# Scores moved forward around an output projection, a half query product moved back, and the last down products split

## The diff under test

Three parts. (1) Half of the second query product of batch 0, which stood ahead of the first scores, stands behind the third value product; the bank plan follows. For two of the four query tiles ACT makes the first masked half, the plain copy and the second masked half in this order, where it made the copy last; DVE makes each low half as soon as its inputs are there, and PE waits for all three copies by the bank's own semaphore. (2) The scores of unit 11 come directly behind the output projection of batch 0, ahead of the weighings of unit 9; unit 10 has no scores of its own, so the weighings of units 9 and 10 follow each other. (3) The last down products (chunks 4 and 5) are taken apart: the two products that read only the high part of chunk 4 wait for ACT's high copy alone, the other three for the low part as before. At the end of batch 1 the two high ones of tile 0 stand ahead of the middle chunks of tile 1, and those of tile 1 behind the rest of tile 0. The number of products is the same.

```diff
--- before.py
+++ after.py
@@ -41,7 +41,9 @@
 DOWN_RUN = FC // 2
 V_TILES = {(0, 0): (0,), (0, 1): (1,), (0, 2): (2, 3), (1, 0): (0, 1), (1, 1): (2,), (1, 2): (3,)}
 WARM_UP = 8
+MASKED_BY_ACT = ((0, 0), (1, 1))
 X2T_UNIT = 2 * UNITS - 2
+PROJECTION_UNIT = UNITS + 1
 
 HIGH_LOW = ("high", "low")
 HL_PAIRS = ((0, 0), (0, 1), (1, 0))
@@ -105,13 +107,13 @@
         b, s = divmod(n, STEPS)
         return [(("pv", b, s // (2 * KT)), [6 + s // (2 * KT)])] if s % (2 * KT) == 0 else []
 
-    jobs += [(("q", 0, 1), [5])] + scores_of(0)
-    jobs += [(("v", 0, 2), [4])]
+    jobs += scores_of(0)
+    jobs += [(("v", 0, 2), [4]), (("q", 0, 1), [5])]
     for u in range(B * UNITS):
-        if u + 1 < B * UNITS:
+        if u + 1 < B * UNITS and u != PROJECTION_UNIT + 1:
             jobs += scores_of(u + 1)
-        if u == UNITS + 1:
-            jobs += [(("delta", 0), [7])]
+        if u == PROJECTION_UNIT:
+            jobs += [(("delta", 0), [7])] + scores_of(u + 2)
         if u == X2T_UNIT:
             jobs += [(("x2t", 0), [2])]
         for n in weighed_in(u):
@@ -227,6 +229,7 @@
         x1_ready, x1b_ready, x2_ready = per_batch("x1_ready"), per_batch("x1b_ready"), per_batch("x2_ready")
         k_high_ready = sem("k_high_ready")
         q_high_ready = [[sem(f"q_high_ready{b}{c}") for c in range(DC)] for b in range(B)]
+        q_copied = [[sem(f"q_copied{b}{c}") for c in range(DC)] for b in range(B)]
         bias_halves = sem("bias_halves")
         q_low_ready = sem("q_low_ready")
         w_gated_ready = sem("w_gated_ready")
@@ -419,16 +422,20 @@
                 nc.scalar.activation(q_sb[:, c, :], ps[:, bank("q", b, c), 0:S], ACT.Identity,
                                      bias=col[:, C_BQ + c:C_BQ + c + 1]).then_inc(*take("q", b, c))
 
-            def take_q_high(b, c):
+            def take_and_mask_q(b, c):
                 act.wait_ge(*filled("q", b, c))
                 act.wait_ge(bias_halves, 1)
                 if b > 0:
                     act.wait_ge(*filled("scores", b - 1, 2 * KT * (c + 1) - 1))
-                for half in range(2):
-                    ins = nc.scalar.activation(q_hl[0][:, half, c, :], ps[:, bank("q", b, c), 0:S], ACT.Identity,
-                                               scale=col[:, C_HALF + half:C_HALF + half + 1],
-                                               bias=bq_half[:, half, c:c + 1])
-                ins.then_inc(q_high_ready[b][c], 1)
+                    act.wait_ge(q_low_ready, DC * (b - 1) + c + 1)
+                def high(half):
+                    return nc.scalar.activation(q_hl[0][:, half, c, :], ps[:, bank("q", b, c), 0:S], ACT.Identity,
+                                                scale=col[:, C_HALF + half:C_HALF + half + 1],
+                                                bias=bq_half[:, half, c:c + 1])
+                high(0)
+                nc.scalar.activation(q_sb[:, c, :], ps[:, bank("q", b, c), 0:S], ACT.Identity,
+                                     bias=col[:, C_BQ + c:C_BQ + c + 1]).then_inc(q_copied[b][c], 1)
+                high(1).then_inc(*take("q", b, c))
             def take_aq(b):
                 act.wait_ge(*filled("aq", b))
                 for c in range(DC):
@@ -532,8 +539,7 @@
             take_x1_t(0)
             square_norms(1, 0)
             gate_high(1)
-            take_q_high(0, 0)
-            take_q(0, 0)
+            take_and_mask_q(0, 0)
             square_norms(1, 1)
             gate_negative(1)
 
@@ -570,8 +576,7 @@
                         take_q(1, 0)
                         down_negative(0)
                     if b == 0 and s == 15:
-                        take_q_high(1, 1)
-                        take_q(1, 1)
+                        take_and_mask_q(1, 1)
                     if b == 1 and s == STEPS - 1:
                         x2_high(0)
 
@@ -752,9 +757,13 @@
                                                   col[:, C_HALF + half:C_HALF + half + 1], None, ALU.mult)
                 ins.then_inc(q_high_ready[b][c], 1)
             def split_q_low(b, c):
-                dve.wait_ge(q_high_ready[b][c], 1)
-                dve.wait_ge(*taken("q", b, c))
                 for half in range(2):
+                    if (b, c) not in MASKED_BY_ACT:
+                        dve.wait_ge(q_high_ready[b][c], 1)
+                    elif half == 0:
+                        dve.wait_ge(q_copied[b][c], 1)
+                    else:
+                        dve.wait_ge(*taken("q", b, c))
                     ins = nc.vector.scalar_tensor_tensor(out=q_hl[1][:, half, c, :], in0=q_sb[:, c, :],
                                                          scalar=col[:, C_HALF + half:C_HALF + half + 1],
                                                          in1=q_hl[0][:, half, c, :], op0=ALU.mult, op1=ALU.subtract)
@@ -1158,7 +1167,10 @@
                 begin("scores", b, 2 * w)
                 if w % KT == 0:
                     pe.wait_ge(*taken("k", b, c))
-                    pe.wait_ge(q_high_ready[b][c], 1)
+                    if (b, c) in MASKED_BY_ACT:
+                        pe.wait_ge(*taken("q", b, c))
+                    else:
+                        pe.wait_ge(q_high_ready[b][c], 1)
                 keys = slice(T * b + P * kt, T * b + P * (kt + 1))
                 def product(n, half):
                     u, v = SCORE_PAIRS[n]
@@ -1220,10 +1232,11 @@
                     "y": y_proj, "k": k_proj, "v": v_proj, "q": q_proj}
             def unit(u):
                 b, w = divmod(u, UNITS)
-                if u + 1 < B * UNITS:
+                if u + 1 < B * UNITS and u != PROJECTION_UNIT + 1:
                     scores(*divmod(u + 1, UNITS))
-                if u == UNITS + 1:
+                if u == PROJECTION_UNIT:
                     out_proj(0, ("delta", 0), range(TT))
+                    scores(*divmod(u + 2, UNITS))
                 if u == X2T_UNIT:
                     transposes(("x2t", 0), x2, x2_ready[0], 2)
                 for n in weighed_in(u):
@@ -1236,9 +1249,9 @@
                     q_proj(0, 1, [1])
                 for job, _ in side_jobs(b, w):
                     side[job[0]](*job[1:])
-            q_proj(0, 1, [0])
             scores(0, 0)
             first_v(2)
+            q_proj(0, 1, [0])
             pe.wait_ge(loaded["wo"], 16)
             for u in range(B * UNITS):
                 unit(u)
@@ -1256,18 +1269,25 @@
                 if chunks[0] == 0:
                     begin("down", b, t)
                 pe.wait_ge(hidden_low_ready, b * (FC // 2) + chunks[-1] // 2 + 1)
-                split_product(ps[:, bank("down", b, t), 0:D], [f for f in chunks if f < UC],
+                split_product(ps[:, bank("down", b, t), 0:D], chunks,
                               lambda u, f: hidden_hl[u][:, f, P * t:P * (t + 1)],
                               lambda w, f: down_hl[w][:, f, :], first=(chunks[0] == 0), end=False)
-                if chunks[-1] == UC:
-                    for w in range(2):
-                        last = nc.tensor.matmul(ps[:, bank("down", b, t), 0:D], hidden_hl[0][:, UC, P * t:P * (t + 1)],
-                                                down_hl[w][:, UC, :], start=False, stop=(w == 1))
-                    last.then_inc(*full("down", b, t))
+            def last_product(b, t, f, u, w, stop=False):
+                return nc.tensor.matmul(ps[:, bank("down", b, t), 0:D], hidden_hl[u][:, f, P * t:P * (t + 1)],
+                                        down_hl[w][:, f, :], start=False, stop=stop)
+            def down_last_high(b, t):
+                pe.wait_ge(hidden_high_ready, (b + 1) * (FC // 2))
+                last_product(b, t, UC - 1, 0, 0)
+                last_product(b, t, UC - 1, 0, 1)
+            def down_last_rest(b, t):
+                pe.wait_ge(hidden_low_ready, (b + 1) * (FC // 2))
+                last_product(b, t, UC - 1, 1, 0)
+                last_product(b, t, UC, 0, 0)
+                last_product(b, t, UC, 0, 1, stop=True).then_inc(*full("down", b, t))
             pe.wait_ge(gate_low_ready, 16)
             pe.wait_ge(up_low_ready, 16)
             pe.wait_ge(*taken("x2t", 0))
-            first_chunks, next_chunks, last_chunks = (range(f, f + 2) for f in range(0, FC, 2))
+            first_chunks, next_chunks = (range(f, f + 2) for f in range(0, UC - 1, 2))
             inner("gate", gate_hl, 0, 0)
             inner("up", up_hl, 0, 0)
             out_proj(1, ("delta", 1), range(TT))
@@ -1282,8 +1302,10 @@
             down(0, 0, next_chunks)
             down(0, 1, next_chunks)
             transposes(("x2t", 1), x2, x2_ready[1], 2)
-            down(0, 0, last_chunks)
-            down(0, 1, last_chunks)
+            for t in range(TT):
+                down_last_high(0, t)
+            for t in range(TT):
+                down_last_rest(0, t)
             pe.wait_ge(*taken("x2t", 1))
             inner("gate", gate_hl, 1, 0)
             inner("gate", gate_hl, 1, 1)
@@ -1294,9 +1316,11 @@
```

(6 more changed lines are left out.)

## The program it belongs to

```python
# cross-attention, per head of 16 features
scores = jnp.clip(jnp.einsum('bhsd,bhtd->bhst', q, k) / 4, -50.0, 50.0)   # masked columns: -50
probs = softmax(scores)
ctx = jnp.einsum('bhst,bhtd->bhsd', probs, v)
delta = layernorm(rs * (ctx @ Wo.T + bo)) * ln_gamma + ln_beta
x = layernorm(x + delta)
# feed-forward
g = (x @ gate_w.T) * gate_s
u = (x @ up_w.T) * up_s
x = layernorm(x + ((silu(g) * u) @ down_w.T) * down_s)
```

## The kernel as it stood

| what | before |
|---|---|
| time, median of 3 runs | 111.12 us (110.45 to 111.26) |
| the profiled execution's own time | 110.22 us |
| its span | 108.4 us |
| PE busy | 101.2 us, 93% |
| PE weight loads busy | 70.2 us, 65% |
| DVE busy | 87.2 us, 80% |
| ACT busy | 75.6 us, 70% |
| POOL busy | 26.3 us, 24% |
| exponentials on ACT | 32 of mean 1114 ns, 33.5 us |
| clips on DVE | 32 of mean 698 ns, 21.8 us |
| granted PE clock | 9 tenths or more in all 40 slices |

### Profiler output for the unedited kernel

The page is one execution under the profiler, slowest core; times in us unless marked ns, Lnnn a source line. Parts: engine busy times, 40 slices in busy tenths (PEclk is TensorE's granted clock), DMA queues, the critical chain, the costliest instruction groups (busy, mean ns, idle before and its releaser), DMA issues. The chain is left out here.

```text
span 108.4 us, 2264 instructions
## 1 busy us (share of the span) xinstructions
PE 101.2 (93%) x842; PEld 70.2 (65%) x842; DVE 87.2 (80%) x215; ACT 75.6 (70%) x116; POOL 26.3 (24%) x42
## 2 busy tenths in 40 slices
PE   6999999999989999999999999998999999999920
PEld 6846467757655655775553744543789998999820
DVE  0747995995888999999899997998979997546481
ACT  3324989959988979898899939999763432534720
POOL 5005932844508000470300030120032030200000
PEclk9999999999999999999999999999999999999999
DMA  3999999999933960069270000000007000020002
GB/s 86 295 288 331 299 409 407 302 321 234 237 48 60 210 126 0 0 121 187 36 145 0 6 0 0 0 0 6 3 0 145 0 6 0 0 97 0 6 0 97
DMA packets 8202, 12.22 MB, mean 113 GB/s; under 512 B 896, under 2 KB 5376, under 8 KB 8192
## 3 DMA queue, kind: packets, MB, share of 16 engines
q1 hardware_dynamic: 6336, 8.13, 23.3%
q0 software_dynamic: 1424, 3.80, 18.9%
q10 hardware_dynamic: 432, 0.15, 0.5%
HBM read 7.75 MB, written 0.52 MB: 76 GB/s over the span
## 5 line engine op out<-in xcount | busy, mean ns | idle before, releaser
L549 ACT ACTIVATE weights<-ps,mask_bias 128x1024 f32<-128x1024 f32 x32 | 33.5, 1114 | 4.5 <-PE ps L1170 4.3
L861 DVE TENSOR_SCALAR weights<-weights 128x1024 f32<-128x1024 f32 x32 | 21.8, 698 | 2.7 <-ACT weights L549 2.4
L1196 PE MATMUL ps<-weights,v_sb 128*17 128x256 f32 x256 | 17.2, 382 | 0.4 <-DVE weights L861 0.4
L341 POOL TENSOR_TENSOR rstd<-var_eps,power 128x2 f32<-128x2 f32 x8 | 7.2, 900 | 35.4 <-DVE var_eps L629 35.4
L1196 PEld LDWEIGHTS ps<-weights,v_sb 128*17 128x17 f32 x256 | 5.6, 96 | 9.9 <-issue 3.6
L1170 PE MATMUL ps<-q_high,k_high 32*128 32x512 f32 x64 | 9.3, 494 | 0.6 <-ACT weights L549 0.6
L509 ACT ACTIVATE hidden_high<-silu 128x512 fp32r<-128x512 f32 x6 | 3.8, 631 | 7.5 <-DVE silu L927 5.2
L588 ACT ACTIVATE silu<-ps,col 128x256 f32<-128x256 f32 (+1 forms) x12 | 5.0, 466 | 5.5 <-PE ps L1034 5.5
L1170 PEld LDWEIGHTS ps<-q_high,k_high 32*128 32x128 f32 x64 | 3.9, 181 | 6.6 <-issue 5.2
L1074 PE MATMUL ps<-w_in_sb,z_t 128*128 128x512 f32 x16 | 7.6, 599 | 0.0
L1170 PE MATMUL ps<-q_high,k_low 32*128 32x512 f32 x64 | 7.6, 395 | 0.0
(11 more groups left out here) (168 smaller groups left out, 252.8 us busy)
## 6 DMA issues: line engine op xcount, KB each, us to landing
ctx_sb<-ctx_t SPq DMA_DIRECT2D x2, 512.0 KB, 6.8
w_in_sb<-w_in SPq DMA_DIRECT2D x3, 256.0 KB, 3.4
gate_sb<-gate_t SPq DMA_DIRECT2D x1, 768.0 KB, 10.2
down_sb<-down_t SPq DMA_DIRECT2D x1, 768.0 KB, 18.0
gate_low<-gate_sb POOLq DMA_DIRECT2D x1, 768.0 KB, 6.9
down_low<-down_sb POOLq DMA_DIRECT2D x2, 384.0 KB, 3.9
row<-rows SPq DMA_DIRECT2D x1, 640.0 KB, 8.9
up_sb<-up_t SPq DMA_DIRECT2D x1, 640.0 KB, 12.6
```

Of the source, the lines that this page charges most:

```text
L341: nc.gpsimd.tensor_tensor(rstd[:, b, :], var_eps[:, b, :], power[:, 0:TT], ALU.pow).then_inc(rstd_ready, 1)
L549: nc.scalar.activation(weights[:, (e - 1) % NE], ps[:, k0:k0 + 2, :].rearrange("p a (h s) -> p (a h) s", h=2), ACT.Exp, scale=SCORE_SCALE, ...
L861: nc.vector.tensor_scalar(w, w, E_HIGH, E_LOW, ALU.min, ALU.max).then_inc(clipped, 1)
L1196: last = nc.tensor.matmul(ps[32 * j:32 * j + HD + 1, bank("pv", b, c), S * half:S * (half + 1)], v_sb[:, b * KT + kt, (2 * c + half) * HG ...
```

## A guess before measuring

It took ACT's waits for scores, then a run of ten exponentials, and PE's wait for the low part at the end as the limits. Gains of 0.2 + 0.3 + 0.2 = 0.7 to 0.8 us gave 110.4 us, range 109.7 to 111.1.

## On the chip

The kernel now needs 1.0% less time.

The changed kernel takes 109.90 us (median), the kernel before 111.12 us. The ratio is 0.9897, 95% interval 0.9867 to 0.9927: 1.0% faster, or 1.1 us, with 0.8 to 1.5 us as the interval. The profiled execution took 109.90 us itself, with a span of 108.1 us.

A forecast was written before the change was run, and what follows sets the result against it.

The forecast's parts named there:

- The step on the projection: Around the output projection: unit 11's scores come about 1.0 us earlier, a new ACT idle of some 0.8 us leaves 0.3 us.
- ten exponentials in 10.45 us set the end: End of batch 1: from step 24, ten exponentials in 10.45 us set the attention's end, so the 0.3 us gain stays.
- The step on the first exponentials: Before the first scores: the half query product leaves the path, ACT waited only 0.22 us, so about 0.2 us is gained.
- The step at the end: Last down products: two of five, 0.12 us each, leave the path behind PE's low-part wait, less a short stop: 0.2 us.
- The rival to a slower time: Four weighings starve ACT longer than the idle saved, and the high-copy stop delays tile 1's middle chunks: 111.6 us; slower, 0.06.

## Afterwards

### Why the prediction was right, and which of its terms were too small

The prediction was 110.4 us within 109.7 to 111.1, from gains of 0.2 us at the first exponentials, 0.3 at the output projection and 0.2 at the end. The kernel took 109.90 us, 1.1 us less than before (interval 0.8 to 1.5), and the traces show 0.96 us from ACT's copy of x1_t, ahead of the attention, to the issue of the last store. The direction and the three places were right. The three gains that the sum named came to 0.32, 0.23 and 0.20 us, 0.75 together, by the trace; another 0.25 us is a wait that the sum didn't know. "Within 1%" had been called the likeliest case with 0.69, "faster by over 1%" had 0.25; the measured 1.03% lies just outside, with an interval on both sides of 1%.

**The main cause.** The largest share comes from placing the scores of unit 11 directly behind the output projection: with that part alone the kernel took 0.9952 of the time of before (0.9926 to 0.9977), 0.5 us, and the stretch from the first exponential of batch 1 to the copy behind its last fell from 18.49 to 18.02 us. With it the exponential of step 22, the first of unit 11, starts 0.98 us sooner; 0.75 us of that are given back ahead of step 24, and a wait of some 0.25 us ahead of step 30 is gone, so 0.49 us are left. The other parts gave 0.32 us ahead of the first exponential and 0.20 us behind the last copy of the high part of the inner product. In the traces of the three parts alone the way from the copy of x1_t to the last store is 0.35, 0.47 and 0.17 us shorter, 0.99 together, and 0.96 with all three. The times of the parts multiply to 0.9945, less of a gain than the 0.9897 of the whole; they are too coarse for parts of 0.2 to 0.3 us, so the first and the last part are shown by the trace and not by the time.

**The step on the projection: right in mechanism, 0.3 us said, 0.23 found.** It was said that ACT's idle 1.86 us would shrink by 1.0 and that most of it would come back as a new idle time of some 0.8 us, since the scores of unit 12 (steps 24 and 25) still had four weighings ahead of them. The trace shows 0.87 us of idle time, then 0.64, and step 24's exponential 9.93 us behind that of step 16, where it was 10.16: 0.23 us of gain. The scores of unit 12 came 0.12 us sooner, as four weighings in a block took 1.85 us where twice two took 1.98. The sum had put the old start of step 24 at 66.56 us, from the printed length of two merged rows; asked for alone it stands at 66.48, so with the new start of 66.3 the same sum gives 0.2 us. With the scores kept two units ahead to the end the 0.64 us vanished and the exponentials ended 0.71 us sooner, so the block of four weighings did take that back.

**The step that failed: "ten exponentials in 10.45 us set the end".** It took the run of ten for one that ACT alone sets. It held a wait. The starts were 0.99 to 1.05 us apart, but 1.24 ahead of step 30, the first of the last two, because DVE was late with the clip of step 26: it had added the residual of batch 0 and taken the moments first, then the weighing and the last scores followed late. With the scores of steps 22 and 23 early, DVE starts that addition 10.21 us behind step 16's exponential instead of 10.92, the clip of step 26 ends 0.68 us sooner, and step 30 starts 0.99 us behind step 29: 0.25 us that the prediction's sum didn't have. With DVE's addition alone moved one clip earlier in the kernel before, and nothing on PE or ACT, step 30 started 1.02 us behind step 29, and the stretch from the first exponential of batch 1 to the copy behind its last fell by 0.22 us in the trace (the time, 0.9976 with 0.9948 to 1.0004, can't show that much).

**The step on the first exponentials: 0.2 said, 0.32 found.** It took the printed idle time of ACT, 0.22 us, as all that could be won. But a printed idle time counts from the end of a row, and rows of one engine overlap by about 0.1 us: the copy ahead of the first exponential started 1.07 us before it in the kernel before and 0.74 in the kernel after, where nothing is waited for. The real wait was 0.33 us. The Trainium skill, "Perfetto Trace Analysis", section "Per-instruction lifecycle: what the profiler-reported window actually captures", has the window of a ScalarE instruction end when its writes are acknowledged, after the point from which the next may begin to prefetch. The trace agrees: exponentials of 1.11 us follow each other every 1.01. The step also gave the gain to the moved product. With the product moved alone the way from the copy of x1_t to the first exponential fell by 0.10 us only and the time not at all (1.0021, 0.9993 to 1.0048), as PE then stood still 0.20 us for the low half of the query; the other 0.22 us come with ACT's new order, which makes the plain copy second instead of third, and with waits that let DVE start on the low half sooner, 2.97 us behind the copy of x1_t instead of 3.49. That PE hands on what it is given was right: its idle 0.43 us ahead of the scores of unit 1, where the moved product now stands, is no longer printed, and from the first exponential to the first of batch 1 the kernel took 28.23 us, before 28.25.

**The step at the end: right in place and size.** It was said that two of five products leave the path behind the low part, less a short stop on the high copy: 0.2 us. The trace has 0.20, from 5.52 to 5.32 us between the last high copy and the last store, the same with this part alone. But the wait for the low part, a term that it kept, is gone: PE comes to the products that read it 1.73 us behind the high copy's start, where it was 1.58 with a wait, and is packed from the high copy on. These 0.15 us are lost; two products of 0.12 us each and a slow first start (0.22 us to the next product instead of 0.12) are saved behind them. In the time of that part alone (1.0016, 0.9983 to 1.0049) it can't be seen.

**The rival to a slower time** said that the four weighings would starve ACT for longer than was saved. They starved it by 0.75 us, start to start, where 0.98 had been won.

### What to carry to other kernels

When a block of work moves ahead in a static order, ask what the next of its kind now has ahead of it: here the scores of one unit gained 0.98 us and those of the next 0.12, and keeping the scores two units ahead to the end was worth 0.61 us more in the trace and brought the time to 0.9856 of that before, where the change alone had 0.9897. The Trainium skill, "Perfetto Trace Analysis", section "Optimization Strategy", advises finding the gaps between slices on the engine in question; here no gap was printed and start-to-start distances had to be read: a merged row of ten exponentials hid a wait of 0.24 us that came from a third engine. For changes of 0.2 us compare stretches of the trace between fixed instructions, as the time of a launch also holds the scatter of what stands ahead of them.

### What had not been expected of the hardware

The stretch up to ACT's copy of x1_t, which none of the changes touches, ended anywhere from 22.93 to 23.99 us in eight traces. Behind that copy the stretches that nothing had touched repeated far better: the way from the first exponential to the first of batch 1 took 28.21 to 28.27 us in all eight. The scatter of the time of one launch, 110.25 to 111.53 us over 28 executions of the kernel before, is of the same size as the first. That the loads cause all of it was not tried; in the two traces of before and after, the second load of x landed 0.7 us later in the one where the copy came 0.68 us later.
